# A row-sum stream over 256 matrix tiles: diagonal tiles in two buffers of their own, known tiles in one run

### Which function is being tuned?

```python
h = relu(layernorm(x))
d = 1 / sqrt(sum(A, axis=-1))
z = leaky_relu(d[:, None] * (A @ (d[:, None] * h)) @ W1 + b1)
S = exp(-sqrt(max(dist2(z), 0) + 1e-10) / 2)      # squared distances of z, by pairs
S = S kept where it is among the 4 largest of its row, else 0
A2 = S + A
out = x + (d2[:, None] * (A2 @ (d2[:, None] * h))) @ W2 + b2   # d2 from the row sums of A2
```

### What was edited?

In each block the unknown tiles are streamed first, then all known ones in one run, then the diagonal tile. Diagonal tiles go into two buffers of their own (`own_tile`, in memory that the pass left unused), with semaphores of their own; the ring of 8 holds the other 15 tiles of a block, and its slots are counted by `turn`. TensorE's order of use follows the new stream: the diagonal tile of the block before stands behind as many known tiles as there are among the first five of the stream.

```diff
-            sb("under_sums", [P, 4 * HW], F32, first_pass)
+            own_tile = sb("own_tile", [P, 2, TW], F32, first_pass)
...
+        own_loaded = [sem(f"own_loaded{i}") for i in range(2)]
...
         def stream(ib):
-            order, low, high = [], 0, ib + 1
-            for pos in range(C - 1):
-                if (pos + 1) * ib // (C - 1) > low:
-                    order.append(low)
-                    low += 1
-                else:
-                    order.append(high)
-                    high += 1
-            return order + [ib]
+            return list(range(ib + 1, C)) + list(range(ib)) + [ib]
...
+        RINGED = C * (C - 1)
...
+        def turn(n):
+            return n // C * (C - 1) + n % C
+
+        def ring_tile(c):
+            return c // (C - 1) * C + c % (C - 1)
+
+        def tile1(n):
+            return own_tile[:, n // C % 2] if n % C == C - 1 else slot1(turn(n) % RB)
+
+        def wait_loaded(engine, n):
+            if n % C == C - 1:
+                engine.wait_ge(own_loaded[n // C % 2], 16 * (n // C // 2) + 16)
+            else:
+                engine.wait_ge(a_loaded[turn(n) % RB], 16 * (turn(n) // RB) + 16)
...
             for n in range(N1):
-                s = n % RB
-                if n >= RB:
-                    free_first(n - RB)
-                sp.dma_start(slot1(s), at[n // C, stream(n // C)[n % C]].rearrange("p r w -> p (r w)")
-                             ).then_inc(a_loaded[s], 16)
+                src = at[n // C, stream(n // C)[n % C]].rearrange("p r w -> p (r w)")
+                if n % C == C - 1:
+                    if n >= 2 * C:
+                        free_first(n - 2 * C)
+                    sp.dma_start(tile1(n), src).then_inc(own_loaded[n // C % 2], 16)
+                else:
+                    if turn(n) >= RB:
+                        free_first(ring_tile(turn(n) - RB))
+                    sp.dma_start(tile1(n), src).then_inc(a_loaded[turn(n) % RB], 16)
...
                 if m < 4:
-                    free_first(N1 - RB + m)
+                    free_first(ring_tile(RINGED - RB + m))
```

More of the change, by code:

```diff
@@ L526, in _ @@
                 if m < SECONDS:
-                    act.wait_ge(a_loaded[m % 4], 16 * (N1 // RB + m // 4) + 16)
+                    act.wait_ge(a_loaded[m % 4], 16 * (RINGED // RB + m // 4) + 16)
                     if m < C - 1:
@@ L811, in add_tile @@
                 total = sums[:, ib % 2]
-                dve.wait_ge(a_loaded[n % RB], 16 * (n // RB) + 16)
+                wait_loaded(dve, n)
                 if pos == 1:
-                    dve.wait_ge(a_loaded[(n - 1) % RB], 16 * ((n - 1) // RB) + 16)
+                    wait_loaded(dve, n - 1)
                     if ib >= 2:
                         dve.wait_ge(rs_ready, ib - 1)
-                    dve.tensor_tensor(total, slot1((n - 1) % RB), slot1(n % RB), ALU.add).then_inc(summed, 2)
+                    dve.tensor_tensor(total, tile1(n - 1), tile1(n), ALU.add).then_inc(summed, 2)
                 else:
                     dve.wait_ge(summed, n)
-                    dve.tensor_tensor(total, total, slot1(n % RB), ALU.add).then_inc(summed, 1)
+                    dve.tensor_tensor(total, total, tile1(n), ALU.add).then_inc(summed, 1)
             centre(0)
@@ L1022, in first_tile @@
                     pe.wait_ge(acc_copied, ib - 1)
-                pe.wait_ge(a_loaded[n % RB], 16 * (n // RB) + 16)
+                wait_loaded(pe, n)
                 pe.wait_ge(hs_ready, jg + 1)
-                a = slot1(n % RB)
+                a = tile1(n)
                 for r in range(JT):
```

### What does the profiler show before the change?

How to read it: one execution, slowest core, us unless ns; L and a number is a source line. 1 busy time by engine, 2 the same in 40 slices (tenths; PEclk the granted TensorE clock), 3 DMA queues, 4 the chain that set the end, 5 groups by cost and what they waited for, 6 DMA issues and landing times. The chain is left out here.

```text
span 2978.7 us, 30315 instructions
## 1 busy us (share of the span) xinstructions
PE 2649.2 (89%) x10760; PEld 1831.0 (61%) x10760; DVE 2478.2 (83%) x1502; ACT 1536.7 (52%) x2292; POOL 928.7 (31%) x741
## 2 busy tenths in 40 slices
PE   1256778999989999798899999999999989999998
PEld 1133334444467787565677777777767766787877
DVE  7776767676669899599999999999999996888887
ACT  1111110000057777444566676766666755787876
POOL 0000000000000000000355465555555525888873
PEclk9667889999999999899999999999999999999999
DMA  8887878786769999100233333323333339999997
GB/s 354 352 367 314 366 307 370 318 360 274 316 265 361 356 356 332 70 0 0 78 105 122 102 128 106 122 96 123 115 119 106 115 119 361 367 391 373 396 370 292
DMA packets 151942, 710.71 MB, mean 239 GB/s; under 512 B 20400, under 2 KB 20784, under 8 KB 83184
## 3 DMA queue, kind: packets, MB, share of 16 engines
q1 hardware_dynamic: 137152, 671.22, 58.2%
q0 software_dynamic: 12944, 33.18, 3.3%
q10 hardware_dynamic: 1696, 4.39, 0.4%
HBM read 696.06 MB, written 12.65 MB: 238 GB/s over the span
## 5 line engine op out<-in xcount | busy, mean ns | idle before, releaser
L543 ACT ACTIVATE v<-zz 128x1024 f32<-128x1024 f32 x512 | 524.5, 1027 | 449.2 <-PE zz L1143 405.1
L696 POOL TENSOR_TENSOR itL<-ringS,itH 128x512 fp32r<-128x512 f32 x384 | 493.4, 1292 | 348.1 <-ACT itH L550 346.2
L915 DVE MAX8 top<-v 128x8 f32<-128x8192 f32 x64 | 555.8, 8684 | 25.9 <-ACT v L543 25.8
L921 DVE FIND_INDEX8 idx<-top,v 128x8 uint32<-128x8192 f32 x64 | 555.8, 8685 | 0.0
L974 DVE TENSOR_TENSOR tL<-ringT,tH 128x1024 fp32r<-128x1024 f32 x300 | 365.1, 1261 | 103.5 <-ACT tH L608 99.8
L1141 PE MATMUL zz<-zTH 128*128 128x512 f32 x1024 | 437.2, 427 | 0.0
L1027 PE MATMUL ab<-ring,v 128*128 128x512 f32 x624 | 307.8, 649 | 131.6 <-DMA ring<-adj_in 71.5
L820 DVE TENSOR_TENSOR sums<-sums,ring 128x2048 f32<-128x2048 f32 x128 | 293.3, 2291 | 156.7 <-DMA ring<-adj_in 153.9
L1143 PE MATMUL zz<-zTH,zTL 128*128 128x512 f32 x1024 | 408.2, 399 | 0.0
L1142 PE MATMUL zz<-zTL,zTH 128*128 128x512 f32 x1024 | 405.8, 396 | 0.0
L759 POOL DMA_INDIRECT nbr<-hs_dram,I x256 | 351.1, 1371 | 87.9 <-issue 82.6
(11 more groups left out here) (129 smaller groups left out, 3834.4 us busy)
## 6 DMA issues: line engine op xcount, KB each, us to landing
v<-adj_in SPq DMA_DIRECT2D x248, 1024.0 KB, 6.9
ringT<-adj_in SPq DMA_DIRECT2D x160, 1024.0 KB, 7.4
ring<-adj_in SPq DMA_DIRECT2D x128, 1024.0 KB, 16.6
ringS<-adj_in SPq DMA_DIRECT2D x384, 256.0 KB, 3.1
v<-x_in ACTq DMA_DIRECT2D x8, 512.0 KB, 8.5
h_dram<-v POOLq DMA_DIRECT2D x8, 512.0 KB, 8.5
xr<-x_in SPq DMA_DIRECT2D x16, 256.0 KB, 5.8
nbr<-hs_dram,I POOLq DMA_INDIRECT x256, 6.2
```

The lines of the kernel that those rows point to most:

```text
L543: act.activation(v[:, (t % 2) * N + p * ZP:(t % 2) * N + (p + 1) * ZP], zz[(t * NP + p) % 3][:, :], ACT.Copy).then_inc(v_copied, 1)
L696: pool.tensor_tensor(itL[:, i % HL], ringS[:, i % RS], itH[:, i % HL].bitcast(F32), ALU.subtract).then_inc(lo_ready, 1)
L915: dve.max(top8[:, t % BLK], v[:, (t % 2) * N:(t % 2 + 1) * N]).then_inc(maxed, 1)
L921: dve.max_index(idx8[:, t % BLK], top8[:, t % BLK], v[:, (t % 2) * N:(t % 2 + 1) * N]).then_inc(top_found, 1)
```

### How fast was the old version?

| what | value |
|---|---|
| time, median of 3 runs | 2981.43 us (2977.79 to 2984.89) |
| profiled execution, own time | 2980.55 us |
| its span in the profile | 2978.7 us |
| TensorE matmul busy | 2649.2 us (89%) |
| VectorE busy | 2478.2 us (83%) |
| ScalarE busy | 1536.7 us (52%) |
| GpSimd busy | 928.7 us (31%) |
| bytes moved, mean rate | 710.71 MB, 239 GB/s |
| product of the first pass, first and last start (line 1027) | 68.7 and 846.1 us |

### What was predicted before the run?

Up to block 10 the first pass was taken as bound by tile transfers, and behind them by TensorE. 18 us won there and 3 in blocks 11 to 15 gave 2981 - 21 = 2960 us, between 2944 and 2977.

### What happened to the run time?

Change in run time: -2.5%.

| | before | after |
|---|---|---|
| time, median | 2981.12 us (2977.79 to 2984.89) | 2908.49 us (2896.92 to 2910.80) |
| ratio | | 0.9748, 95% interval 0.9720 to 0.9777 |
| profiled execution, own time | 2980.55 us | 2910.80 us |
| its span | 2978.7 us | 2908.9 us |
| scaling of block 0, 7, 10, 15 begun (us) | 61.9, 425.0, 574.3, 837.9 | 61.9, 357.7, 499.8, 770.3 |

What follows compares the result with a forecast made beforehand.

Steps and rivals of the forecast that it cites:

- the place of the gain, ahead of block 11: First pass up to block 10: its row sum begins at 545 us instead of 563, 18 us won.
- this mechanism: First pass: the ring, reused in order, stands at the diagonal tile's slot; taking it out wins 18 us by block 10.
- the rate of the transfers: First pass up to block 10: 357 GB/s, 2.94 us per 1 MB tile, so 176 tiles need 532 us with start.
- the forecast 545: Start of block 10's row sum: 532 us of transfers plus a 12 us TensorE lag, 545 instead of 563.
- 18 had been counted: Gain up to block 10: its row sum begins at 545 us instead of 563, 18 us won.
- the 15 us of start: Start of the first pass: some 15 us, included in the 532 us that 176 tiles need.
- A second term: Blocks 9 and 10: TensorE begins its run only after the diagonal tile, an estimated lag of 12 us behind the transfers.
- The later blocks: Blocks 11 to 15, TensorE full: 266 us needed where 271 were taken; at most 5 us to win, say 3.
- The order was taken for a help: Ring of the first pass: tiles that only VectorE reads pass without TensorE; no separate size given.
- The prediction's way to the other side: Blocks 8 to 11: first three tiles at half clock, 42 us added against 18 won, about 3005 us; slower 0.07.

### Why was the prediction wrong?

The direction was right, and so was the place of the gain, ahead of block 11; the size was not: 2960 us were forecast, 2944 to 2977, and 2908.49 were measured.

**The main cause of the gain: the diagonal tiles no longer block the ring.** A diagonal tile can be used by TensorE only when its own row sums have become a scaling, some tiles into the next block. In the ring its slot held up the transfers until then, once a block. The kernel with only the two buffers, in the old order, took 2885.78 us, 0.9651 of the kernel before (0.9630 to 0.9671); the changed kernel with that wait put back, buffers and order kept, took 3001.84 us, 1.0037 of the kernel before. The prediction had this mechanism, and mis-sized it.

**The step that failed: the rate of the transfers.** The prediction took 357 GB/s, the rate of a stretch of the kernel before, for what the transfers can do, hence 2.94 us for a tile and 532 us for the 176 tiles up to block 10. But that rate was an outcome of the hole: the column beside it said that the DMA engines were busy for 0.86 of that stretch. With the hole gone they are busy all the time and move 422 GB/s, 1.0486 MB / 422 = 2.48 us a tile. A block takes 42.3 us where it took 51.9, while the prediction's rate allowed no less than 16 x 2.94 = 47. So the row sum of block 10 began at 495.8 us and not at the forecast 545: 67 us earlier than before, where 18 had been counted. The row that showed the rate was among those read; what was missing was to divide rate by share (357 / 0.86 = 415).

The page "HBM Reference" of the Trainium skill, section "Specifications (TRN2)", says that a core that streams alone measures about 425 GB/s, well above its share of about 358 when both cores of a pair stream. The trace agrees with the first: 421 GB/s over 100 to 400 us; no run here shows the second. By the 425 of the Trainium skill's page "HBM Reference" the 176 tiles would have taken an estimated 434 us instead of 517, before the 15 us of start.

A second term missed the other way, and by luck took back part of this. The prediction let TensorE end 12 us behind the transfers at block 10. With its own 15 us of start and 2.48 us a tile, the transfers are done at an estimated 452, so the lag was 44. The prediction had the transfers as the limit up to block 10; with the new order they were it only up to block 7. Blocks 8 to 10 took 44.4, 47.4 and 51.0 us from row sum to row sum, and VectorE's sums stood complete 9.7, 13.5 and 17.1 us before TensorE came to turn them into row sums.

**The later blocks gave little, as forecast.** At most 5 us were to be had behind block 10, where TensorE binds, and 3 were counted: from the row sum of block 10 to that of block 15 it was 271.1 us before and 270.4 after (495.8 to 766.2). With the buffers alone it was 266.6, so the bound was good and the order kept the gain from it.

**The order was taken for a help, and it costs.** The prediction said that unknown tiles, whose scaled rows do not exist yet and which only VectorE reads, would pass without TensorE. The new order alone took 3005.00 us, 1.0063 of the kernel before (1.0040 to 1.0087), and the full change is slower than the buffers alone, 0.9748 against 0.9651. TensorE has nothing to do at the head of a block: from 350 to 560 us, blocks 8 to 11, it idled for 25.8 us with the new order and 0.2 with the old, and the first pass ended 25.5 us later. Before block 8 this is hidden, since the transfers bind there: block 7 came at 357.7 and 358.1 us.

The prediction's way to the other side, a slow clock that makes the first three known tiles of blocks 8 to 11 cost 42 us more and the kernel take 3005, named another mechanism; that the order alone measured 3005 is a coincidence. Over 350 to 560 us the granted clock was 0.92 in the changed kernel and 0.94 with the buffers alone. After the pauses of blocks 8 to 11 the changed kernel's first tile took 5.5, 5.9, 6.1 and 3.7 us where later ones took 3.6: about 7 us more in all, worked out from these rows. With the buffers alone the first tiles of these blocks cost about 8 us more in the same way, so a slow clock is not where the difference lies.

The order alone also lengthened the blocks before block 8, to 53.2 us from 51.9. TensorE makes the row sums too, and with its known tiles in one run at the end it was still multiplying when VectorE's last addition ended: the row sums of blocks 3 to 7 began 1.1 to 4.5 us after that end, 13.1 us in all, where in the kernel before each began within 0.1. Block 7's row sum began 13.9 us later than before (428.4 against 414.5), so these waits are nearly all of the loss there.

### What carries over to other kernels?

A rate read from a profile is a limit only if its engines were busy all the time; divide it by their share before using it as the floor of what a change can give. In a ring that is reused in order, one tile that is used late sets the pace of all: give it a place of its own, which here was worth 3.5% and needed two buffers. A change of order that starves the engine that will bind later is paid for later, so try the two halves of a change by themselves.

### What was not expected of the hardware?

Some of VectorE's additions grew longer, and not through the rate of the transfers. Of the 240 additions of 128 x 2048 in the changed kernel, 226 took 2.25 to 2.29 us, as all did before, and 14 took 2.82 to 3.17. Those 14 are just the ones that began while GpSimd's only subtraction of a block, 1.26 to 1.28 us long, was running. The two at 662 and 719 us ran while the queue moved 246 and 280 GB/s (over 6 us each), less than the 341 of the kernel before over 100 to 400 us, where none was long. In block 9 the long one is among the three additions of the second row:

```profile
408.66 1.28 POOL L666 TENSOR_TENSOR zTL<-v,hh 128x512 fp32r<-128x512 f32 x1 [42.33 <-ACT hh L468]
```

```profile
406.52 7.96 DVE L833 TENSOR_TENSOR sums<-sums,ring 128x2048 f32<-128x2048 f32 x3
```

Three additions in a row took 7.08 us in the kernel before. There GpSimd's subtraction fell into VectorE's hole, in block 5 for instance:

```profile
277.54 1.26 POOL L653 TENSOR_TENSOR zTL<-v,hh 128x512 fp32r<-128x512 f32 x1 [21.71 <-ACT hh L455]
```

With the buffers alone 14 were long in the same way, and in the two runs that kept the hole none was. No run moved the subtraction by itself, so that it is the cause is read from the times alone.

The transfers of 1 MB kept 421 GB/s over 300 us with VectorE busy for 274.2 of them, so both were nearly full at once.
